# Projections of a 64-wide attention as three one-pass products, with the loop over groups outside

**Profiler page.** How to read it: one execution, slowest core, us unless ns; L and a number is a source line. 1 busy time by engine, 2 the same in 40 slices (tenths; PEclk the granted TensorE clock), 3 DMA queues, 4 the chain that set the end, 5 groups by cost and what they waited for, 6 DMA issues and landing times.

```text
span 2059.1 us, 32302 instructions
## 1 busy us (share of the span) xinstructions
PE 1800.5 (87%) x10666; PEld 1216.5 (59%) x10666; DVE 1302.1 (63%) x3898; ACT 1062.9 (52%) x2854; POOL 902.9 (44%) x1013
## 2 busy tenths in 40 slices
PE   4998899957888855999999999999999975799994
PEld 2666688833334323677777777777777755555552
DVE  5775544446776855778777777778777766422222
ACT  3333344325665542666666666666666652344441
POOL 3992000013212001555555555555555551588884
PEclk9999899958999986999999999999999995899997
DMA  5000020000001010000000000000000009155556
GB/s 155 1 1 1 2 62 1 1 0 1 1 1 42 1 44 0 1 1 1 1 1 1 1 1 1 1 1 1 1 1 1 1 1 327 39 84 83 83 83 166
DMA packets 61425, 61.69 MB, mean 30 GB/s; under 512 B 13136, under 2 KB 58320, under 8 KB 61264
## 3 DMA queue, kind: packets, MB, share of 16 engines
q0 software_dynamic: 15360, 20.98, 6.4%
q1 hardware_dynamic: 45904, 38.65, 5.8%
HBM read 40.48 MB, written 19.14 MB: 29 GB/s over the span
## 4 chain that ended last, share of the span: by engine, by line
PE 61%; DVE 17%; ACT 8%; issue 7%; POOL 4%; DMA 2%; SPq 0%; ACTq 0%; POOLq 0%; DVEq 0%
PE banks L1827 8%; PE banks L1787 7%; PE banks L1818 6%; PE banks L1809 5%; PE banks L1797 4%; DVE con L1093 3%; PE banks L2004 3%; PE banks L1631 3%; PE banks L1839 2%; POOL wdT L725 2%; PE banks L1881 2%; PE banks L1693 2%; PE banks L1901 2%; PE banks L1923 2%; PE banks L1856 2%
## 5 line engine op out<-in xcount | busy, mean ns | idle before, releaser
L1787 PE MATMUL banks<-wide_k,wide_q 128*128 128x512 f32 (+3 forms) x1024 | 309.5, 384 | 3.9 <-DVE con L1044 1.2
L1420 ACT ACTIVATE wugT<-wugT,con 128x512 f32<-128x512 f32 (+1 forms) x256 | 170.8, 668 | 127.3 <-DVE con L1044 127.2
L657 POOL TENSOR_TENSOR wugT<-wugT,con 128x512 f32<-128x512 f32 (+1 forms) x256 | 232.9, 935 | 2.3 <-DVE con L1016 2.2
L1044 DVE CUSTOM_DVE_ANT_0 wugT<-banks,wide_mask 128x512 f32<-128x512 f32 (+1 forms) x256 | 158.4, 619 | 94.4 <-PE banks L1787 88.0
L668 POOL TENSOR_TENSOR attn<-attn 128x320 f32<-128x320 f32 x128 | 111.3, 870 | 241.0 <-DVE attn L1004 241.0
L1787 PEld LDWEIGHTS banks<-wide_k,wide_q 128*128 128x128 f32 x1024 | 167.5, 191 | 71.3 <-issue 25.5
L1827 PE MATMUL banks<-late,attn 128*128 128x384 f32 x512 | 191.6, 498 | 2.0 <-DVE attn L1009 1.2
L1093 DVE TENSOR_REDUCE con<-banks 128x1 f32<-128x512 f32 x256 | 163.9, 682 | 43.6 <-PE banks L1869 43.3
L1809 PE MATMUL banks<-attn 128*64 128x256 f32 x1280 | 173.2, 392 | 0.0
L2004 PE MATMUL banks<-w,late 128*128 x320 | 158.2, 618 | 2.2 <-issue 1.3
L1251 DVE TENSOR_TENSOR late<-late,banks 128x256 f32<-128x256 f32 x80 | 33.7, 422 | 197.3 <-ACT late L1553 160.1
(11 more groups left out here) (310 smaller groups left out, 4228.9 us busy)
## 6 DMA issues: line engine op xcount, KB each, us to landing
w<-in_L_ffn_w_dram SPq DMA_DIRECT2D x32, 256.0 KB, 6.1
late<-in_L_ffn_w_dram SPq DMA_DIRECT2D x16, 256.0 KB, 6.2
y_rows<-wqkv1T SPq DMA_DIRECT2D x1, 2176.0 KB, 7.9
x<-in_L_attn_x_dram SPq DMA_DIRECT2D x4, 512.0 KB, 8.9
late<-in_L_ffn_wq_dram SPq DMA_DIRECT2D x2, 1024.0 KB, 7.3
late<-in_L_ffn_wo_dram SPq DMA_DIRECT2D x1, 2048.0 KB, 9.0
h_rows<-wugT SPq DMA_DIRECT2D x1, 2048.0 KB, 7.0
y_rows<-x SPq DMA_DIRECT2D x1, 2048.0 KB, 13.1
```

What stands on the lines that cost most here:

```text
L657: nc.gpsimd.tensor_tensor(p, p, rinv[:, m:m + 1].to_broadcast([P, n]), ALU.mult).then_inc(at.sem["norm"], 1)
L1044: nc.vector.tensor_tensor_reduce(at.prob(a)[:, 0:kk], sc, wide_mask[:, S - kk:S], -1.0, 3.0e38, ALU.add, ALU.min, negmax[:, a:a + 1]).then ...
L1420: nc.scalar.activation(at.prob(m)[:, 0:n], at.prob(m)[:, 0:n], ACT.Exp, bias=negmax[:, m:m + 1], scale=-1.0, accum_out=rowsum[:, m:m + 1]) ...
L1787: ins = nc.tensor.matmul(sbank[:, 0:keys], wide_q[:, side, i, qcols], wide_k[:, side, w, 0:keys], start=(w == 0), stop=(w == 1))
```

**Timings so far.**

| what | value |
|---|---|
| time, median of 3 runs | 2063.83 us (2058.55 to 2068.04) |
| span of the profiled execution | 2059.1 us |
| TensorE busy | 1800.5 us (87%) |
| VectorE busy | 1302.1 us (63%) |
| ScalarE busy | 1062.9 us (52%) |
| GpSimd busy | 902.9 us (44%) |
| chain that ended last, TensorE's share | 61% |
| projections of the 64-wide attention (L1827), busy | 191.6 us |

**Computes.**

```python
def _L1_ffn_ref(x, ln_w, ff_ln_w, wq, wk, wv, wo, wg, w1, w3, w2):
    ...
    B, S, D = x.shape                       # 4, 512, 256
    h = _rms(x, ln_w)
    q = (h @ wq).reshape(B, S, NHEADS, HEAD_DIM)      # 32 heads of 64
    k = (h @ wk).reshape(B, S, KVHEADS, HEAD_DIM)     # 8 heads of 64
    v = (h @ wv).reshape(B, S, KVHEADS, HEAD_DIM)
    q, k = _rope(q, k)
    ...
    scores = jnp.einsum('bqhd,bkhd->bhqk', q, k) / np.float32(np.sqrt(HEAD_DIM))
    causal = jnp.tril(jnp.ones((S, S), bool))
    scores = jnp.where(causal[None, None], scores, jnp.float32(-1e+30))
    attn = jax.nn.softmax(scores, -1)
    o = jnp.einsum('bhqk,bkhd->bqhd', attn, v).reshape(B, S, NHEADS * HEAD_DIM)
    x = x + o @ wo
    ...                                     # routing and experts follow
```

**Change tried.** The order of the rounds becomes group outside, sequence inside. The weights of one group are loaded at a time into one of two raw buffers (`wide_raw`), ScalarE rounds them to fp32r (high part) and GpSimd takes the difference (low part); this is done for the next group in slots 5 and 11 of the first of four rounds, and for the first group before the prologue. The input is split in the same manner: ScalarE writes the high part of all 8 banks, VectorE then the low part of each. A projection is six one-pass matmuls (high x high, high x low, low x high, for each half of the inputs) in place of two float32 ones.

```diff
-        wide_xT = region.take(DC, B * S)
+        wide_xh = operands("wide_xh", DC * B * S).rearrange("p (c n) -> p c n", c=DC)
+        wide_w = in_late("wide_w", 0, 2, 2, DC, QKV)
+        wide_xl = [in_late("wide_xl0", 2 * 2 * DC * QKV, B * S), operands("wide_xl1", B * S)]
+        wide_raw = [to[:].rearrange("p c n -> p (c n)")[:, 0:DC * QKV].rearrange("p (c n) -> p c n", c=DC) for to in (xnT, wo1p)]
...
-                5: [("values", -1, 9)],
+                5: [("values", -1, 9), ("split", 0, 0)],
...
-                11: [("turn", 0, 4), ("high", 1, 3)],
+                11: [("turn", 0, 4), ("high", 1, 3), ("split", 0, 1)],
...
         def sequence_of(n):
-            return (n >> (G64.bit_length() - 1)) & (B - 1)
+            return n & (B - 1)
         def group_of(n):
-            return n & (G64 - 1)
+            return n >> (B.bit_length() - 1)
+        def split_in(rnd):
+            g = group_of(rnd) + 1
+            return g if rnd % B == 0 and g < G64 else None
...
+            def load_group(g):
+                for a, first, n in ((wq, 0, 256), (wk, 256, 64), (wv, 320, 64)):
+                    sync.dma_start(wide_raw[g % 2][:, :, first:first + n],
+                                   a[:, n * g:n * g + n].rearrange("(c p) n -> p c n", p=P)).then_inc(ld_wide[g % 2], 16)
+            load_group(0)
...
+            sync.wait_ge(n1["y_ps"], 2 * B)
+            load_group(1)
...
+            for g in range(2, G64):
+                sync.wait_ge(wide_lo, DC * (g - 1))
+                load_group(g)
...
+            def low_weights(g, c):
+                pool.wait_ge(wide_hi, DC * g + c + 1)
+                nc.gpsimd.tensor_tensor(wide_w[:, g % 2, 1, c, :], wide_raw[g % 2][:, c, :], wide_w[:, g % 2, 0, c, :],
+                                        ALU.subtract).then_inc(wide_lo, 1)
...
+            def turned_x(sems):
                 for b in range(B):
+                    for c in range(DC):
+                        v.wait_ge(sems["xT_act"], DC * b + c + 1)
+                        cols = slice(S * b, S * b + S)
+                        nc.vector.scalar_tensor_tensor(wide_xl[c][:, cols], bank[b * DC + c], lnw[:, c:c + 1], wide_xh[:, c, cols],
+                                                       ALU.mult, ALU.subtract).then_inc(sems["xT_dve"], 1)
...
+            def turned_x(sems):
                 for b in range(B):
+                    for c in range(DC):
+                        act.wait_ge(sems["xT_ps"], DC * b + c + 1)
+                        nc.scalar.activation(wide_xh[:, c, S * b:S * b + S], bank[b * DC + c], ACT.Identity, scale=lnw[:, c:c + 1]
+                                             ).then_inc(sems["xT_act"], 1)
+            def high_weights(g, c):
+                act.wait_ge(ld_wide[g % 2], 48 * (g // 2 + 1))
+                if g >= 2:
+                    act.wait_ge(a2.sem["qkv_ps"], TB * B * (g - 1))
+                nc.scalar.activation(wide_w[:, g % 2, 0, c, :], wide_raw[g % 2][:, c, :], ACT.Copy).then_inc(wide_hi, 1)
...
+                        g = group_of(n)
+                        if a == 0 and n % B == 0:
+                            pe.wait_ge(wide_lo, DC * g + DC)
                         for c in range(DC):
-                            ins = nc.tensor.matmul(at.ybank("qkv", a)[:, 0:QKV], wide_xT[:, c, first:first + P], w_qkv(n, c),
-                                                   start=(c == 0), stop=(c == DC - 1))
+                            to, x_h, x_l = at.ybank("qkv", a)[:, 0:QKV], wide_xh[:, c, first:first + P], wide_xl[c][:, first:first + P]
+                            nc.tensor.matmul(to, x_h, wide_w[:, g % 2, 0, c, :], start=(c == 0), stop=False)
+                            nc.tensor.matmul(to, x_h, wide_w[:, g % 2, 1, c, :], start=False, stop=False)
+                            ins = nc.tensor.matmul(to, x_l, wide_w[:, g % 2, 0, c, :], start=False, stop=(c == DC - 1))
                         ins.then_inc(at.sem["qkv_ps"], 1)
```

More of the change, by code:

```diff
@@ L97, in two_layers, with in_late @@
         wqkv1T = sb("wqkv1T", [P, DC, QKV])
+        late_at = -(-nc.sbuf_base // 32) * 32
         late = Region(sb("late", [P, DC * G64 * QKV + 2 * G64 * D]))
-        wgrp = late.take(DC, G64, QKV)
+        late.take(DC, G64, QKV)
         wo_sb = late.take(2 * G64, D)
         late.reuse()
+        def in_late(name, first, *shape):
+            return nc.alloc_sbuf_tensor_at(name, [P, *shape], F32R, offset=late_at + 4 * first)[:]
         wg_sb = sb("wg_sb", [P, DC, E])
@@ L281, in two_layers @@
         wide_k = operands("wide_k", 4 * S).rearrange("p (u h n) -> p u h n", u=2, h=2)
-        region = Region(second.enter_context(nc.sbuf_tensor("attn2", [P, 10 * S + 512 + 1280 + 4 * S + 512 + DC * B * S], F32)))
+        region = Region(second.enter_context(nc.sbuf_tensor("attn2", [P, 10 * S + 512 + 1280 + 4 * S + 512], F32)))
         wide_bufs = shared_buffers(10)
@@ L476, in two_layers @@
         ld_e = [sem(f"ld_e{e}") for e in range(E // 2)]
+        ld_wide = [sem(f"ld_wide{i}") for i in range(2)]
+        wide_hi, wide_lo = sem("wide_hi"), sem("wide_lo")
         block = ctx.enter_context(nc.Block())
@@ L665, in pool_work @@
                             normalise(n - 1, at.units + a - at.behind)
+                    elif kind == "split" and split_in(n):
+                        low_weights(split_in(n), a)
                     elif kind == "qkv":
@@ L703, in _ @@
             nc.gpsimd.memset(zeros, 0.0).then_inc(m5["zero"], 1)
+            for c in range(DC):
+                low_weights(0, c)
             pool_work(a2, prologue(2), 0)
@@ L981, in _ @@
             v.wait_ge(xn_all, 3 * NT)
-            def turned_x(sems, all_xT, scale=None):
+            def turned_x(sems):
                 for b in range(B):
[L985 to L991, removed]
+                    for c in range(DC):
[3 more added lines that the diff above has]
+                                                       ALU.mult, ALU.subtract).then_inc(sems["xT_dve"], 1)
             def rope(at, n, t, v_dst):
@@ L1134, in _ @@
             dve_norm(v, 4, 1e-5, xn, hn, rms=True)
-            v.wait_ge(ld_l1, 16 * 10)
-            turned_x(a2.sem, wide_xT, lnw)
+            v.wait_ge(ld_l1, 16 * 4)
+            turned_x(a2.sem)
             wide(prologue(2), 0, 0)
@@ L1412, in turned_qk, with act_work @@
                 nc.scalar.activation(dst, src, ACT.Copy, scale=at.hd ** -0.5 if is_q else 1.0).then_inc(at.sem["m_sb"], 1)
-            def act_work(at, ops, it, par, all_xT, b):
+            def act_work(at, ops, it, par):
                 def exponentials(rnd, m):
@@ L1453, in act_work @@
                         turned_qk(at, n, (par + d) % 2, a)
+                    elif kind == "split" and split_in(n):
+                        high_weights(split_in(n), a)
                 if held is not None:
@@ L1500, in wide @@
             def wide(ops, it, par):
-                act_work(a2, ops, it, par, wide_xT, sequence_of)
+                act_work(a2, ops, it, par)
             narrow()
@@ L1508, in _ @@
                 nc.scalar.activation(std[:], var[:], ACT.Sqrt).then_inc(ln_std, 1)
[L1509 to L1512, removed]
+            act.wait_ge(ld_l1, 16 * 4)
+            turned_x(a2.sem)
+            for c in range(DC):
+                high_weights(0, c)
+            act.wait_ge(a2.sem["xT_dve"], B * DC)
             wide(prologue(2), 0, 0)
@@ L1766, in turn_all_x, with pe_work @@
                         ins.then_inc(sems["xT_ps"], 1)
-                for half in ("xT_dve", "xT_act"):
-                    pe.wait_ge(sems[half], B)
-            def pe_work(at, ops, it, par, n_y, w_qkv, w_out):
+                pe.wait_ge(sems["xT_dve"], B * DC)
+            def pe_work(at, ops, it, par, n_y, w_out):
                 spare = 1 if ops is at.windows["steady"] else 0
@@ L1931, in wide @@
                 pe_work(a2, ops, it, par, a2.y_before(window, it) if n_y is None else n_y,
-                        lambda n, c: flat(wgrp[:, c, bass.ds(group_of(n), 1), :]),
                         lambda n, c: flat(wo_sb[:, bass.ds(group_of(n) * 2 + c, 1), :]))
             narrow()
-            pe.wait_ge(ld_l1, 16 * 10)
+            pe.wait_ge(ld_l1, 16 * 4)
             turn_all_x(a2.sem, 4, hn)
```

**After the run.** New time over old: 0.9934, so faster.

The kernel takes 2052.82 us, median of 8 runs (2039.28 to 2058.03), against 2066.79 us before (8 runs, 2058.55 to 2070.26). The ratio is 0.9934, with a 95% interval of 0.9915 to 0.9953: 14 us faster.

A forecast was written before the change was run, and what follows sets the result against it. TensorE was taken to pace the 64-wide rounds: of 31 us spared about 25 arrive, less 1 us for splits and about 4 us at the start, stated as net 20 to 25 us; forecast 2041 us, range 2027 to 2057 us.

The forecast's parts named there:

- 25 us arrive: 64-wide attention rounds: of 31 us spared on TensorE over 128 projections, about 25 us would shorten the kernel.
- 1 us for the splits: Weight copies on ScalarE and subtractions on GpSimd beside rounds, for seven of eight groups: 1 us charged for all.
- 4 us for the start: Before the first projection: splitting the first group's weights and the two-step splitting of x add about 4 us.
- The price of the products: Each 128-token projection: six one-pass products take about 1.05 us instead of 1.29 us, sparing 0.24 us.
- The share that arrives: 64-wide rounds: a fifth of TensorE's spared time returns as a wait, leaving about 25 of 31 us.
- one fixed stretch: After a round's last projection, rotation, splitting and copying until the turning of the keys (1216.51 to 1223.29) stay as they are.
- TensorE sets the pace: 64-wide rounds: TensorE, busy 98.47 of 100 us, paces them, so what it is spared mostly shortens the stage.
- The strongest way to a slower kernel: 64-wide rounds: nothing saved, seven splits delay probabilities in full, 4 + 23 us more, 2091 us; slower by over 0.5%: chance 0.06.
- the loop through the other engines: In the slower case, the loop through VectorE, GpSimd and ScalarE, not TensorE, holds the round, so nothing is saved.
- the 3.3: In the slower case, each split's two ScalarE copies and two GpSimd subtractions delay the probabilities in full, 3.3 us.

**Why the prediction was right, and where its sum was off.**

**The outcome and its cause.** The kernel became 14 us faster (2066.79 to 2052.82 us, ratio 0.9934) because a projection by six one-pass products takes TensorE 1.06 us where two float32 matmuls take 1.29 us, and a round of the 64-wide attention, which holds four projections, falls from 27.27 to 26.64 us. With float32 products put back and all else of the change kept, rounds went back to 27.26 us and the kernel to 2071.8 us. Forecast were 2041 us, with a range of 2027 to 2057: the direction and the range held, the gain was put at 23 us and was 14. The terms of the forecast (25 us arrive, 1 us for the splits, 4 us for the start) add to 20 us, not to the 23 that it took off.

**The price of the products was right.** It was taken from one-pass scores of the same 384 columns (two in 0.35 us, so six in 1.05 us); 1.06 us were measured. The Trainium skill, page "FP8 and Floating Point Precision", section "TensorE Precision Notes", says that true float32 goes through the array in four passes, which would make it eight passes against six. The trace comes near that: two float32 matmuls take 1.29 us, 3.7 times the 0.35 us of two one-pass ones of the same width.

**The share that arrives was too large.** A fifth of the spared time was let go, as a wait behind the last projection of a round. A third stays away: in a round 4 x 0.23 = 0.92 us are spared, 0.63 us arrive. The forecast saw one fixed stretch, from the last projection to the turned keys; there are two. The other runs from the scores of slot 3 (a round has 16 slots) through VectorE's masking, low parts and rotation and a copy on ScalarE to the output projection of slot 7, 5.7 us long in both kernels, and the second projection lies inside it. In the stretch from the last projection to the turned keys the margin was small: before, VectorE was idle for 0.41 us ahead of the rotation of the last projection, waiting for TensorE; after, it goes on without a gap, so the projection is no longer what VectorE waits for. Two runs show that the two stretches hold the round. With four of the six products left out, 2.8 us less for TensorE, a round fell by only 0.23 us. With one sine product per projection left out, 0.23 us less for VectorE each time, it fell by 0.47 us, 0.23 and 0.24 in just these two stretches. After the change TensorE is 97% busy, and yet nearly all that the first of these runs took from it beyond this returned as waits.

The Trainium skill, page "Perfetto Trace Analysis", section "Identifying the Most-Contended Engine", says that the matmul busy share is not a good measure of how close a kernel is to roofline. How close this one is no run here shows; but the share did not tell what sparing would bring either. The forecast read 98.47 of 100 us busy as "TensorE sets the pace", and a third of what was spared stayed away; with four of six products gone, TensorE was still busy for 90.04 of 100 us, although it now waited in both stretches.

**The splits were priced too low.** One microsecond was charged for all seven splits beside a round, because neither ScalarE nor GpSimd is full. With the splits left out every round from the third on takes 26.65 us; with them six rounds take 27.32 us, 0.67 us more each, and the second round, which holds the seventh, 27.09 instead of 26.54 us. From the first to the last projection that is 4.3 us. The two weight copies on ScalarE stand on the chain that ended last in each of the six, GpSimd's subtractions in none: ScalarE, busy for 69.68 of 100 us, still delays what stands behind a 0.51 us copy when VectorE waits for just that.

**The start was about right, and one gain was not foreseen.** For the splitting of the input and of the first weights 4 us were forecast; from the normalisation to the first projection it is 2.8 us more, and the first round takes 28.7 instead of 28.0 us. The second round is 2.3 us shorter although it holds a split, which no term of the forecast covers; it goes along with a granted clock that is at its lower level at other times than before, and no run tests that by itself. That it made up for half of the splits' cost was luck.

**The strongest way to a slower kernel** was that the loop through the other engines holds the round, so that nothing is saved, and that the splits cost 3.3 us each. The loop is real, but of 0.92 us spared in a round it keeps only 0.29 us, and a split costs 0.67 us, a fifth of the 3.3.

**What to carry to other kernels.**

Before counting what a busy engine is spared, go through one round by intervals and ask of each whether another engine's queue already spans it without a gap; only the intervals outside such stretches shrink in full. A wait of 0.4 us in the row of the other engine is the margin there: here 0.23 us saved on each of the projections ahead of it used it up. Small work that is put beside a full round costs by whose queue it enters and who waits behind it; how full that engine is did not tell the cost here.

**What the runs showed of the hardware that was not expected.**

The first projections after run at half the clock. TensorE is idle for 3.45 us ahead of the first product, and equal products then start 0.32 us apart, against 0.18 us in the rounds:

```profile
797.76 0.66 PE L1869 MATMUL banks<-wide_w,wide_xh 128*128 128x384 f32 x1 [3.45 <-POOL wide_w L677]
...
798.54 0.52 PE L1871 MATMUL banks<-wide_w,wide_xl 128*128 128x384 f32 x1
798.86 0.52 PE L1869 MATMUL banks<-wide_w,wide_xh 128*128 128x384 f32 x1
```

Windows there, two of the kernel before and then the same two of the kernel after (the granted clock stands under PEclk):

```profile
core 0: us, PE busy (x) PEld busy (x) DVE busy (x) ACT busy (x) POOL busy (x), PEclk, DMA share, GB/s
790.00:800.00 10.00, 5.60 (x16) 2.23 (x15) 3.49 (x11) 2.10 (x6) 1.96 (x2) 0.87 0.00 0
820.00:830.00 10.00, 7.34 (x28) 4.83 (x27) 9.19 (x31) 5.79 (x18) 7.65 (x8) 0.84 0.01 2
...
790.00:800.00 10.00, 6.55 (x30) 5.85 (x28) 6.28 (x12) 5.34 (x9) 1.95 (x2) 0.67 0.11 33
820.00:830.00 10.00, 6.30 (x22) 4.84 (x22) 3.81 (x15) 4.78 (x11) 0.75 (x1) 0.62 0.01 2
```

From 800 to 820 us the granted clock is 0.50 in both kernels, the lower of the two levels (1.2 GHz); in the steady rounds it is 1.00 (2.4 GHz). Before, the first projection, at 789.11 us, still ran while the clock was 1.00 (789 to 794 us); after, it starts at 797.76 us, and the clock from 797 to 800 us is 0.50. Before, TensorE was idle for only 0.87 us ahead of its first projection; that the longer wait brought the clock down is not shown by a run of its own. At the lower clock the six products of the first projection take about 2 us, longer than the float32 pair there before (1.54 us), and the first round is 0.7 us longer although it has less work for TensorE. In the second round it is the other way: before, it began at 817.06 us, with the clock at 0.50 until 820 us and at 0.84 up to 830 us; after, it began at 826.42 us, and the clock from 830 us on is 1.00.
